# Cross attentions of a two-layer decoder: other PSUM banks in the prologue and the tail, and another order of the work around them

### What does this kernel compute?

```python
def _L0_xattn_ref(x, y, mask, Wq, bq, Wk, bk, Wv, bv, Wo, bo, num_heads):
    q = (x @ Wq + bq).reshape(Bx, Tq, num_heads, d)
    k, v = ...
    att = scale * jnp.einsum('bthd,bThd->bhtT', q, k)
    att = att * mask - 10000000000.0 * (1.0 - mask)
    att = jax.nn.softmax(att, axis=-1)
    out = jnp.einsum('bhtT,bThd->bthd', att, v).reshape(Bx, Tq, Emb)
    return out @ Wo + bo

def _L1_xattn_ref(q, k, v, norm_w, norm_b, norm1_w, norm1_b, Wq, bq, Wk, bk, Wv, bv, Wo, bo):
    ...                                   # layer norms of q, k, v; projections Q, K, V
    A = jax.nn.softmax(scale * jnp.einsum('blhe,bshe->bhls', Q, K), axis=-1)
    O = jnp.einsum('bhls,bshd->blhd', A, V) + Q
    out = jnp.transpose(O, (0, 2, 1, 3)).reshape(b, l, H * E)
    return layernorm(out, norm1_w, norm1_b) @ Wo + bo + out

x = _layernorm(x + _L0_xattn_ref(x, ctx, mask, ...))
x = _layernorm(x + _L1_xattn_ref(x, ctx, ctx, ...))
```

### Which lines change?

In both prologues the pieces take two pairs of banks in turn (4 and 5, 6 and 7) and are put in another order, with waits to match. In the first cross-attention GpSimd adds the output bias to the groups 2 and 3 of X one step earlier and ahead of a subtraction. In the second one, ScalarE copies the scores ahead of the other work in the first three steps; in the tail the outputs 3 to 6 of batch 0 get banks 0 to 3, the outputs are spread otherwise over the steps 15 to 18, the next output's transpose goes ahead of the former one's projection, and the regrouping of batch 1 stands ahead of the outputs of its step on GpSimd, ScalarE and VectorE.

```diff
@@ -713,11 +713,17 @@
 
         def turn_bank(g):
 
-            return 6 if g >= 2 else 2 * g
+            return (0, 2, 6, 4 if first else 6)[g]
+
+        def turn_q_bank(g):
+
+            return 6 if g == NG - 1 else 4
 
         def leave_bank(r):
 
-            return 7 if first or r < TB else LAST.index(r)
+            if first or r < 3 or r == TB - 1:
+                return 7
+            return r - 3 if r < TB else LAST.index(r)
 
         def regroup(copy, b, piece):
 
@@ -736,7 +742,7 @@
                 eng.wait_ge(by_act.sem, sum(BY_ACT))
                 eng.wait_ge(by_dve.sem, BY_DVE)
 
-        LEAVES = [] if first else [(13, 0), (14, 1), (15, 2), (15, 3), (16, 4), (16, 5), (17, 6), (17, 7), (18, 8)]
+        LEAVES = [] if first else [(13, 0), (14, 1), (15, 2), (16, 3), (16, 4), (17, 5), (18, 6), (18, 7), (18, 8)]
 
         def leaving(s):
 
@@ -858,11 +864,11 @@
                 for s in range(T + 6):
                     if s < T:
                         add_less(s)
+                    if s in (1, 2):
+                        pool.wait_ge(x_turned.sem, s + 2)
+                        add_bo(s + 1)
                     if 0 <= s - 1 < T:
                         lower(s - 1)
-                    if s in (2, 3):
-                        pool.wait_ge(x_turned.sem, s + 1)
-                        add_bo(s)
                     if 0 <= s - 5 < T:
                         power_y(s - 5)
                     if T < s < T + 4:
@@ -882,13 +888,14 @@
                         regroup_first(0, 0, range(4 * (s - TB), 4 * (s - TB) + 4))
                     if s in (TB + 3, TB + 4):
                         regroup_first(0, 1, range(8 + 4 * (s - TB - 3), 12 + 4 * (s - TB - 3)))
+                    if s in (T, T + 1):
+                        regroup_first(1, 0, range(BY_POOL[0] // 2 * (s - T), BY_POOL[0] // 2 * (s - T + 1)))
+                    if s == T + 2:
+                        regroup_first(1, 1, range(8, 8 + BY_POOL[1]))
                     for w in leaving(s):
                         if w == 0:
                             power_o(0)
                         leave(w, 0, TB)
-                    if s in (T, T + 1):
-                        regroup_first(1, 0, range(BY_POOL[0] // 2 * (s - T), BY_POOL[0] // 2 * (s - T + 1)))
-                regroup_first(1, 1, range(8, 8 + BY_POOL[1]))
                 grouped(pool, 1)
                 add_last(0)
                 power(o_var, TB + 1, omv, orstd, P, slice(TB, T)).then_inc(o_rs.sem, 1)
@@ -900,8 +907,10 @@
         def _(pe):
             def turn_x(g):
                 reach(pe, x_out, g - 1)
-                if g >= 2:
+                if g >= 2 and turn_bank(g) == 6:
                     pe.wait_ge(kv_out.sem, g + 2)
+                elif g >= 2:
+                    pe.wait_ge(q_out.sem, 2)
                 for j in range(G):
                     src = X[:, g * G + j, :] if first else xn[:, g * G + j, :]
                     for k in range(DC):
@@ -913,6 +922,10 @@
                     pe.wait_ge(weights_in.sem, 16 * len(WEIGHTS))
                 pe.wait_ge(x_out.sem, g + 1)
                 reach(pe, q_out, g)
+                if g == 2 and first:
+                    pe.wait_ge(x_out.sem, NG)
+                if g >= 2 and not first:
+                    pe.wait_ge(qt_out.sem, g - 1)
                 for c in range(DC):
                     for k in range(DC):
                         last = nc.tensor.matmul(ps[:, 4 + c, :], wt["Wq"][:, k, c * P:(c + 1) * P], xTg[:, g % 2, k, :], start=(k == 0), stop=(k == DC - 1))
@@ -920,15 +933,12 @@
 
             def turn_q(g):
 
-                pe.wait_ge(q_out.sem, g + 1)
-                if g < 2:
-                    pe.wait_ge(x_out.sem, g + 3)
-                else:
+                pe.wait_ge(q_out.sem, min(g + 2, NG))
+                if turn_q_bank(g) == 6:
                     pe.wait_ge(kv_out.sem, 7)
-                reach(pe, qt_out, g)
                 for j in range(G):
                     for k in range(DC):
-                        last = nc.tensor.transpose(ps[:, 6 + j // 2, (j % 2 * DC + k) * P:(j % 2 * DC + k + 1) * P], qT_all[:, g * G + j, k, :], ident[:, :])
+                        last = nc.tensor.transpose(ps[:, turn_q_bank(g) + j // 2, (j % 2 * DC + k) * P:(j % 2 * DC + k + 1) * P], qT_all[:, g * G + j, k, :], ident[:, :])
                 last.then_inc(qt_done.sem, 1)
 
             def turn_ctx():
@@ -967,10 +977,8 @@
             def place_values(u):
                 b, v = divmod(u, 2)
                 pe.wait_ge(kv_out.sem, 3 + u)
-                if u in (1, 2):
+                if u == 1 or u == 2 and not first:
                     pe.wait_ge(x_out.sem, u + 2)
-                    if not first:
-                        pe.wait_ge(qt_out.sem, u)
                 if u == 0:
                     pe.wait_ge(consts.sem, 1)
                     if not first:
@@ -985,24 +993,29 @@
                 if s == 0:
                     if not first:
                         sum_wo()
+                    place_values(0)
                     project(1)
-                    place_values(0)
                     turn_x(2)
-                    if not first:
-                        turn_q(0)
+                elif s == 1 and first:
+                    turn_x(3)
+                    place_values(1)
+                    project(2)
+                    place_values(2)
                 elif s == 1:
+                    turn_q(0)
+                    place_values(1)
                     project(2)
-                    place_values(1)
                     turn_x(3)
-                    if not first:
-                        turn_q(1)
+                elif s == 2 and first:
+                    project(3)
+                    place_values(3)
                 elif s == 2:
+                    turn_q(1)
+                    place_values(2)
                     project(3)
-                    place_values(2)
                     place_values(3)
-                    if not first:
-                        turn_q(2)
-                        turn_q(3)
+                    turn_q(2)
+                    turn_q(3)
             turn_x(0)
             if first:
                 pe.wait_ge(weights_in.sem, 16 * (len(WEIGHTS) + 1))
@@ -1033,8 +1046,10 @@
             def turn(n, r):
                 if r == 0:
                     pe.wait_ge(exped.sem, n + 1)
-                    if n == 0:
+                    if n == 0 and first:
                         pe.wait_ge(q_out.sem, NG)
+                    elif n == 0:
+                        pe.wait_ge(qt_out.sem, NG)
                 reach(pe, turned_out, 3 * n + r - 1)
                 for c in range(*TURNS[r]):
                     last = nc.tensor.transpose(ps[:, 4 + (3 * n + r) % 2, (c - TURNS[r][0]) * P:(c - TURNS[r][0] + 1) * P],
@@ -1082,9 +1097,12 @@
                     pe.wait_ge(o_out.sem, r + 1)
                 else:
                     grouped(pe, r // TB)
-                    if r == TB:
+                    if r == 3:
                         pe.wait_ge(copied.sem, 2 * T)
-                reach(pe, y_out, min(r, TB) if not first else r)
+                if first or r < 3:
+                    reach(pe, y_out, r)
+                elif r >= TB - 1:
+                    pe.wait_ge(y_out.sem, 3 if r < TB else TB)
                 if r == 0:
                     pe.wait_ge(kv_out.sem, 7)
                 for k in range(DC):
@@ -1121,16 +1139,20 @@
                 if first and 0 <= s - 4 < T:
                     turn_o(s - 4)
                 for w in leaving(s):
-                    if 0 <= w - 1 < TB:
+                    if w < 3:
+                        if w:
+                            leave(w - 1)
+                        turn_o(w)
+                    else:
+                        if w < TB:
+                            turn_o(w)
                         leave(w - 1)
-                    if w < TB:
-                        turn_o(w)
             if not first:
                 for n in range(TB + 1):
+                    if n < TB:
+                        turn_o(LAST[n])
                     if n:
                         leave(LAST[n - 1])
-                    if n < TB:
-                        turn_o(LAST[n])
 
         @block.scalar
         def _(act):
@@ -1152,7 +1174,7 @@
 
                 act.wait_ge(qt_done.sem, g + 1)
                 for j in range(G):
-                    src = ps[:, 6 + j // 2, j % 2 * D:(j % 2 + 1) * D].rearrange("p (c i d) -> p c i d", c=DC, i=4)
+                    src = ps[:, turn_q_bank(g) + j // 2, j % 2 * D:(j % 2 + 1) * D].rearrange("p (c i d) -> p c i d", c=DC, i=4)
                     last = nc.scalar.activation(o_all[:, g * G + j, :].rearrange("p (i c d) -> p c i d", c=DC, i=4), src, ACT.Copy)
                 last.then_inc(qt_out.sem, 1)
 
@@ -1226,26 +1248,29 @@
                         exps(s - 2)
             else:
                 for s in range(T + 3):
+                    if s < 3:
```

(38 more changed lines are left out.)

### What did one profiled run look like?

How to read it: one execution, slowest core, us unless ns; L and a number is a source line. 1 busy time by engine, 2 the same in 40 slices (tenths; PEclk the granted TensorE clock), 3 DMA queues, 4 the chain that set the end, 5 groups by cost and what they waited for, 6 DMA issues and landing times. The chain is left out here.

```text
span 1720.5 us, 28958 instructions
## 1 busy us (share of the span) xinstructions
PE 1510.4 (88%) x9966; PEld 1155.9 (67%) x9966; DVE 847.3 (49%) x2047; ACT 701.8 (41%) x1129; POOL 493.6 (29%) x502
## 2 busy tenths in 40 slices
PE   7788839999997798999999798997897599999993
PEld 4567838999997574344443265675675499999992
DVE  3758753444442675776676073554356343232332
ACT  2235414333332563266666532221464241444442
POOL 4477654222222124100000011112375333122222
PEclk9999968999999898699999999999899699999997
DMA  9691143222222969022530160000000222233234
GB/s 266 243 336 48 57 163 89 38 38 38 36 38 39 344 215 159 15 39 46 64 42 3 52 254 1 1 0 9 1 2 1 104 76 79 44 47 51 47 47 110
DMA packets 101605, 141.16 MB, mean 82 GB/s; under 512 B 11132, under 2 KB 89418, under 8 KB 99146
## 3 DMA queue, kind: packets, MB, share of 16 engines
q1 hardware_dynamic: 87162, 120.59, 24.8%
q0 software_dynamic: 14304, 18.75, 6.6%
HBM read 73.25 MB, written 66.06 MB: 81 GB/s over the span
## 5 line engine op out<-in xcount | busy, mean ns | idle before, releaser
L2586 PEld LDWEIGHTS ps<-m_rowsT,v_all 128*128 128x128 f32 x2496 | 291.8, 194 | 16.6 <-DVE m_rowsT L2702 10.2
L2586 PE MATMUL ps<-m_rowsT,v_all 128*128 128x128 f32 x2496 | 299.7, 279 | 3.5 <-DVE m_rowsT L2698 3.5
L2596 PE MATMUL ps<-experts_w,m_hid 128*128 (+1 forms) x1064 | 245.5, 380 | 2.1 <-DVE m_out L2735 1.3
L2521 POOL DMA_INDIRECT sums<-m_out,m_rows x78 | 121.1, 1552 | 412.3 <-DVE m_out L2735 220.1
L2118 ACT ACTIVATE experts_w<-ps 128x512 f32<-128x512 f32 (+1 forms) x304 | 167.7, 574 | 134.0 <-PE ps L2080 93.3
L2149 DVE TENSOR_REDUCE t_nm<-ps 128x1 f32<-128x1024 f32 (+7 forms) x176 | 177.4, 1028 | 70.3 <-PE ps L2049 68.6
L2596 PEld LDWEIGHTS ps<-experts_w,m_hid 128*128 128x128 f32 x1064 | 195.2, 191 | 25.2 <-issue 2.9
L2641 ACT ACTIVATE v_all<-experts_w 128x2048 f32 x78 | 148.3, 1903 | 22.6 <-DMA experts_w<-in_w_L 20.2
L2720 DVE TENSOR_TENSOR m_hid<-ps,m_gate 128x512 f32<-128x512 f32 x55 | 38.0, 691 | 191.6 <-ACT m_gate L2650 191.4
L2077 PE MATMUL ps<-experts_w 98*128 98x512 bf16 (+3 forms) x384 | 114.9, 334 | 6.4 <-ACT experts_w L2118 4.3
L2048 PE MATMUL ps<-experts_w 96*128 96x512 bf16 (+3 forms) x384 | 108.6, 363 | 8.5 <-POOLq L2000 4.2
(11 more groups left out here) (413 smaller groups left out, 2681.2 us busy)
## 6 DMA issues: line engine op xcount, KB each, us to landing
queue_rows<-zeros SPq DMA_DIRECT2D x16, 2080.0 KB, 18.6
experts_w<-in_w_L SPq DMA_DIRECT2D x8, 2048.0 KB, 14.1
experts_w<-in_w_L SPq DMA_DIRECT2D x9, 1536.0 KB, 14.6
m_rows<-queue_rows SPq DMA_DIRECT2D x78, 130.0 KB, 2.1
experts_w<-q_parts SPq DMA_DIRECT2D x48, 128.0 KB, 4.7
experts_w<-k_parts SPq DMA_DIRECT2D x48, 128.0 KB, 7.6
v_all<-sums SPq DMA_DIRECT2D x8, 512.0 KB, 6.5
q_parts<-d_part_q SPq DMA_DIRECT2D x4, 768.0 KB, 7.6
```

Source lines behind the costliest of these rows:

```text
L2521: pool.indirect_dma_start(sums, bass.IndirectOffsetOnAxis(ap=rows[:, r % NB, :].bitcast(U32)[:, D:D + 1], axis=0), out[:, (lead + r) % 3, ...
L2586: last = nc.tensor.matmul(ps[:, 2 + 2 * m + c // 4, (c % 4) * P:(c % 4 + 1) * P], entering, row, start=(k == 0), stop=(k == DC - 1))
L2596: last = nc.tensor.matmul(ps[:, 1, 0:D], hid[:, n % 2, c * P:(c + 1) * P], leaving, start=(c == 0), stop=(c == FC - 1))
```

### What were the times without the change?

| | us |
|---|---|
| median of 3 runs | 1715.88 |
| range of them | 1709.99 to 1716.1 |
| the profiled execution | 1721.7 |
| its span | 1720.5 |
| TensorE busy | 1510.4 (88%) |
| VectorE busy | 847.3 (49%) |
| ScalarE busy | 701.8 (41%) |
| GpSimd busy | 493.6 (29%) |

### Faster or slower?

The edit saved 1.1% of the run time.

The changed kernel took 1698.62 us (median of 5, 1696.17 to 1700.78) against 1716.1 us (median of 5, 1709.99 to 1720.56): a ratio of 0.9891, 95% interval 0.987 to 0.9913. That is 17.5 us less. Its profiled execution took 1697.4 us, with a span of 1696.0 us.

What follows compares the result with a forecast made beforehand. The prediction took the path to be held by TensorE, the busiest engine, waiting on other engines in three stretches. Terms of 5, 4 and 8 us sum to 17 us, all ahead of the second mixture of experts: 1699 us, range 1688 to 1709.

Steps and rivals of the forecast that it cites:

- 5 us from the first cross-attention's start: First cross-attention: GpSimd's two bias additions moved one step ahead take about 4.7 us off; 5 us, bank turns included.
- 4 us from the second one's prologue: Second cross-attention's prologue: 3.7 us a step of waits and slow transposes go, 7.3 us over two steps; 4 us remain.
- 8 us from its tail: Second cross-attention's tail: own banks and the regrouping first save 6 us, last projections beside VectorE's work some 2 us more.
- a new wait: Second prologue: the projection waits behind ScalarE's copy of the turned queries, some 2 us a step less what it replaces.
- The forecast's first step: Tail: with own banks and the regrouping first, the 6 us between the last mix and its result's addition should go.
- The second step: Tail: the last projections then run beside VectorE's work rather than behind it, for some 2 us more.
- The strongest way to no gain: VectorE's postponed batch 0 outputs follow the regrouping, waits behind ScalarE eat the prologue's gain: some 5 us remain, 1711 us.

Runs made afterwards that it cites:

- a form that is not held: Kernel before with the first cross-attention's VectorE normalisation also writing an accumulator, which nothing reads: 1710.63 us, ratio 0.9972 to the kernel before.

### Why was the prediction right, and where its steps were not?

The forecast was 1699 us, 17 us less, as 5 us from the first cross-attention's start, 4 us from the second one's prologue and 8 us from its tail; measured were 1698.62 us against 1716.1 us, 17.5 us less. The main cause is what it named: three stretches in which TensorE stood waiting got shorter, and nothing downstream gave it back. With one part put back at a time the kernel took 1703.25 us (GpSimd's two bias additions behind the subtractions again), 1704.63 us (the second prologue as before) and 1705.33 us (its tail as before), against 1698.62 us: 4.6, 6.0 and 6.7 us, 17.3 us together. That this comes so close to 17.5 us is in part chance: the runs of one kernel spread over 5 to 14 us, and the bank turns of the first prologue, 3.2 us in the traces, were in all three kernels. That the sum of the forecast came so close is in part luck too: the second prologue was put too low, the tail too high, and the tail gained by a step that the forecast did not have.

**The bias additions were mis-sized in the trace and near the mark in the time.** The forecast put 5 us on them and on the first prologue's bank turns (its pieces in two pairs of PSUM banks instead of one) together, with the additions moved into time in which GpSimd waits anyway. That holds for the first, behind which GpSimd still idled 3.64 us; the second now holds a subtraction up by about 1.5 us. Put back, the two cost 4.6 us. In the profiled executions the first cross-attention gained about twice the forecast, 3.2 us up to the scores of tile 3 and 6.5 us up to tile 8. Of the surplus, 2.8 us is one instruction: a VectorE normalisation of 0.40 us was held 4.68 us while GpSimd ran, and in the changed kernel 1.84 us. With identical code in this stretch another execution held it 4.08 us, so the surplus is not wholly the change's. In a form that is not held (0.53 us) the kernel before ran 1710.63 us, 5.8 us faster (2 to 8 us by the interval), with the additions where they were; part of that may lie in the second prologue, which ran at a higher clock in its trace. The additions and the hold probably share one cost, late work on GpSimd beside work that VectorE must do: each change alone shortens the same stretch, from 37.23 us to 29.32 us and to 31.84 us. But the additions moved alone into the kernel before gained only 1.9 us; why they are worth less there stays open. What the first prologue's bank turns are worth in time was not separated: the traces give 3.2 us.

**The second prologue's term was too small, since much of it is TensorE's clock.** The forecast counted 3.7 us a step over two steps, for waits of 1.08 and 1.71 us and for eight transposes at 1.94 us instead of 1.06 us, less some 2 us a step for a new wait: 4 us, though 7.3 us less twice 2 us is 3.3 us. The new wait behind ScalarE's copy is 1.88 us, as estimated. With the old prologue put back the kernel took 6.0 us more. Between the scores of tile 0 and of tile 3, where the pieces were moved, the old order took 44.47 us where TensorE's granted clock was 0.85 of full speed, and 39.23 us, with the same waits, where it was 1.00; the new order took 38.36 us at 0.96. So the order as such is worth about 1 us (some 2.4 us, as an estimate, without the new order's own fall, one projection of 5.23 us instead of 3.67 us), and a fall of the clock behind the old waits costs some 5 us in the executions that have it. The forecast counted the slow transposes, but not that a projection behind them slows down as well (5.09 us, the next one 3.70 us), and took the fall for a part of every execution. Which executions had it apart from the traces is not shown.

**The tail gained about what was said, by neither of the steps that were named.** The forecast's first step was that the regrouping (the copies of batch 1's heads into output tiles), put first, and banks of their own for the outputs would let TensorE's last projections and all else start 6 us earlier. The regrouping did end 9.0 us earlier after the last scores, and that was worth nothing: with only the regrouping put back behind the outputs the kernel took 1698.81 us, no slower. In VectorE's order the outputs of batch 0 that the regrouping overtook were then done behind it, and the statistics of batch 1's outputs started 1.6 us later than before. The second step, put at 2 us, was that the last projections would run beside VectorE's work. With the regrouping put back they start together with the statistics, 38.0 us behind the last scores against 37.6 us in the kernel before, so neither the lead nor the new banks of batch 0's outputs had gained anything up to there. Yet the rest of the tail took 17.6 us instead of 23.8 us. What gained is the new order of TensorE's last eight outputs: the next output's transpose goes ahead of the former's projection. Before, each projection waited 0.47 us for ScalarE's copy of the transpose just done, and an output came every 1.82 us; now it comes every 1.08 us. VectorE's eight final additions, which waited up to 1.34 us for TensorE before one and took 11.6 us from the first start to the last end, now end 5.5 us after the first began. That is 6.2 us of the 6.8 us by which the end of the tail shortened. No run tried this order alone; it is put down to it because these eight outputs have the same banks and waits in both kernels.

**The strongest way to no gain** was that VectorE's postponed outputs and the new waits would leave only 5 us. The postponement was real, and it ate the regrouping's lead as feared; the new waits were real, 1.88 us each. They did not eat the gain because in the tail it came from the order on TensorE, and in the prologue from the clock.

### What carries over to other kernels?

Before you count the gain of moving work earlier, look for the engine that does what was postponed: the regrouping came 9 us sooner and bought nothing. Where work passes from one engine to another and back, put the next piece's first half ahead of this piece's second half: with the next transpose ahead of the former's projection TensorE no longer waited for ScalarE's copy, and the end of the tail was 6 us shorter. Work that only has to be done sometime belongs where its engine idles ahead of a long wait, not in the first busy steps of a pipeline. And take more than one trace before sizing a term from it: with the code of the stretch unchanged, one held instruction was 4.08 or 1.84 us long, and one prologue took 58.2 or 55.1 us.

### What did the runs show of the hardware?

A VectorE tensor_scalar from SBUF to SBUF (128x256, 0.40 us by itself) that starts while GpSimd runs a tensor_tensor of 256 columns or more ended 0.14 to 0.17 us after a GpSimd instruction ended, in all 93 such cases of the seven traces without the accumulator. In 91 of them it was the instruction that was running (so 1.84 us in the changed kernel, and 2.44 us in its tail beside one GpSimd addition of 2.35 us). In two it was the one behind it (4.08 and 4.68 us). In these two the next GpSimd instruction followed at once, but so it did behind the hold of 1.84 us; what decides between the two is not shown. With an accumulator output the instruction took 0.53 to 0.54 us all 16 times, and a VectorE tensor_tensor with one input in PSUM took 0.41 to 0.43 us in the kernel before and the changed one, beside the same GpSimd work. The Trainium skill, in SBUF — State Buffer, section Who interferes with whom, says that of VectorE in a two-port mode and GpSimd whoever issues first gets the pair of ports that they share, for the whole instruction, that a tensor_scalar can run in such a mode, and that the form which writes out its accumulator is not among these. The traces agree, with 1.84 against 0.54 us, but for the two holds through two GpSimd instructions in a row, which are longer than one whole instruction.

TensorE's granted clock fell at different places of the same instruction order. In the old second prologue it was 0.88 of full speed up to the scores of tile 0 and 0.85 from there to tile 3 in one execution, 0.68 and 1.00 in another; 1.00 is the full 2.4 GHz, and the values below it are mixes of that and of 1.2 GHz. The waits in front were the same in both, 1.08 and 1.71 us in front of the transposes that took 1.94 us at the lower and 1.06 us at the full clock, and 3.84 us in front of the first transposes.
